# Constants waited for later in two linear attentions, and squares of two norms taken by groups inside loops

## The chip, the cores and the metric

The kernel runs on one core of a Trainium2 chip. The metric is the device time of one execution in microseconds, the median of several. Five engines run side by side, each with its own instruction stream, and synchronise by semaphores: TensorE (PE in the profile: matmuls), VectorE (DVE), ScalarE (ACT), GpSimd (POOL), and SyncE (SP), which here issues the transfers.

## The reference

Two layers of a perceiver on `x` of shape (32, 64, 128), that is 2048 tokens of 128. Each step adds to the residual: `x = x + step(layernorm(x))`. Layer 0 has cross attention to a context of 1601 rows, a linear attention with rotary positions, and a feed-forward; layer 1 has cross attention, a linear attention and a mixture of experts. The parts that the change touches, in short:

```python
# linear attention, layer 0: rope(q), rope(k), v = x @ W + b, without a softmax; layer 1 the same with each row of scores normalised
out = einsum(scores, v) @ Wo + bo
# feed-forward of layer 0
rmsnorm(x, w) = x * rsqrt(mean(x * x) + 1e-5) * w
h = x + rmsnorm(attention(x) @ wo, attn_norm_w)            # causal, 16 heads of 8
dense = h + rmsnorm((silu(h @ w1) * (h @ w3)) @ w2, ff_norm_w)
sparse = rmsnorm(two best of eight experts(x), moe_norm_w)
out = dense + sparse
```

## The kernel before

The tokens lie in SBUF as 16 tiles (`NT`) of 128 tokens in `x_tok`, handled in 4 groups (`NG`) of 4 tiles (`GT`). Each part of the network is one or more blocks; a block ends when all engines have ended it, and the next then starts on all of them. Inside a block each engine's order is written out by hand, and semaphores link them.

Two lanes of PSUM banks link TensorE to its consumers: `Fill` waits until a bank is free and writes it, `Take` waits until it is full, reads it and frees it. `vl` is emptied by VectorE and `sl` by ScalarE. Before its first use, the consumer marks each bank as free by small instructions on scratch.

`Norm` (from L92) is the layer norm. `begin` takes statistics of the four tiles of a group on VectorE (L104, L105) and adds a small constant to four variances (L109, a 4-element instruction per partition). ScalarE takes the root (L130). `finish` takes the reciprocal (L114) and scales the four tiles (L116), counting each in `nm.ready`. ScalarE takes all four roots in `nm.scalar` before it copies anything for the projection.

In `linear_attention_0` SP issues ten transfers of weights and biases (L644 to L649, counted in `consts`). GpSimd, TensorE, ScalarE and VectorE each wait for all ten. GpSimd then forms `xb`, the residual plus the output bias, of all 16 tiles (L654); it is used by TensorE in `output` (L707) and guards the writing of `x_tok` by ScalarE (L730). TensorE transposes the normalised tiles of a group (L665), ScalarE copies them to `xnT` (L732), TensorE projects (L674), VectorE adds the biases out of PSUM (L748) and applies the rotary positions (L753, L760, L763). The stages of the four groups are skewed against each other. `linear_attention_1` has the same start (constants L826 to L831, L837, L848, L926, L857, L943), but ScalarE does not wait for the constants there.

The feed-forward of layer 0 is four blocks: routing, experts, causal attention and `feed_forward`. In `causal_attention` a loop over three groups and a last group written out form scores, exponentials, values and the output projection, which VectorE copies to `t.proj` (L1747). ScalarE first copies the next but one group's input (L1684), then takes the exponentials (L1666), whose input comes from GpSimd (L1552).

`Rms` (from L1243) is the norm without a mean. `squares` is one ScalarE instruction per tile with a sum (L1271), VectorE makes the mean of a group (L1258), ScalarE the root (L1276), VectorE the reciprocal (L1262) and the scaling (L1264). In `feed_forward` ScalarE runs `rms_a.scalar` on `t.proj` (16 squares, with the root of group g behind the squares of group g + 1), VectorE adds the input (L1857), TensorE transposes, ScalarE copies to `hT` (L1838). The sparse norm's roots follow. Then TensorE, ScalarE and VectorE loop over four groups: four gates (L1844) and four products (L1865) from eight matmuls (L1819), the down projection (L1825), and its copy to `ffn` (L1866). After the loop come the 16 squares of `ffn`, roots, scalings and the addition to `x_tok` (L1872). GpSimd adds `x_tok` and `h` to the sparse part meanwhile (L1796, L1799).

Of the kernel before, what the change touches and what calls it, by code (L numbers as in the profile page):

```python
# [13 lines left out]
ALU = mybir.AluOpType  # L14
# [578 lines left out]
def linear_attention_0(nc, io, x_tok, ident):  # L593
# [4 lines left out]
    with ExitStack() as stack:  # L598
# [119 lines left out]
        def _(act):  # L718
            take = Take(act, sl)
            act.wait_ge(consts, 16 * N_CONSTS)  # L720
# [52 lines left out]
def linear_attention_1(nc, io, x_tok, ident, moe_sems):  # L773
# [5 lines left out]
    with ExitStack() as stack:  # L779
# [54 lines left out]
        @block.gpsimd  # L834
        def _(pool):
            pool.wait_ge(consts, 16 * N_CONSTS)
            pool.tensor_tensor(xb[:, :, :], x_tok[:, :, :], under(bo[:, :], NT), ALU.add).then_inc(xb_ready, 1)  # L837

        @block.tensor
        def _(pe):  # L840
            v, s = Fill(pe, vl), Fill(pe, sl)
            pe.wait_ge(consts, 16 * N_CONSTS)
# [9 lines left out]
            def project(g):  # L852
                pe.wait_ge(nm.ready, GT * (g + 1))
                turn(lambda c: nm.xn[:, GT * g + c, :])
                s.wait_emptied()
                for n in range(GT * g, GT * (g + 1)):
# [73 lines left out]
        def _(dve):  # L930
            take, step = Take(dve, vl), Chain(dve, chain)
            for _ in range(vl.banks):
                dve.memset(ones[:, :], 1.0).then_inc(vl.free, 1)
                dve.wait_ge(vl.free, _ + 1)
            dve.wait_ge(consts, 16 * N_CONSTS)
            nm.vector(dve, x_tok, step)
# [306 lines left out]
class Rms:  # L1243
# [8 lines left out]
    def vector(self, dve, src, gain, step, after=lambda g: None):  # L1252

        for g in range(NG + 1):
            if g < NG:
                part = slice(GT * g, GT * (g + 1))
                dve.wait_ge(self.sq_ready, GT * (g + 1))
                dve.tensor_scalar(self.var[:, part], self.var[:, part], 1.0 / D, RMS_EPS, ALU.mult, ALU.add).then_inc(self.var_ready, 1)  # L1258
            if g > 0:
                part = slice(GT * (g - 1), GT * g)  # L1260
                dve.wait_ge(self.std_ready, g)
                step(dve.reciprocal(self.rstd[:, part], self.std[:, part]))  # L1262
                for c in range(part.start, part.stop):
# [1294 lines left out]
```

## Time and profile before

| | us |
|---|---|
| median of 3 runs | 1814.92 |
| lowest and highest | 1809.66, 1819.16 |
| the profiled execution | 1824.18 |
| its span in the profile | 1822.3 |
| busy: PE, DVE, ACT, POOL | 1527.7, 1224.4, 784.1, 537.2 |

The span runs from the first to the last instruction of the profiled execution. Places in it: linear attention 0 from about 213 to 283, routing to attention from 283 to 532, `feed_forward` from 532 to 609, cross attention of layer 1 from 609 to 1606, linear attention 1 from 1606 to 1708, the mixture of experts to the end. The granted clock is that of TensorE: 1.0 is 2.4 GHz and 0.5 is 1.2 GHz. A timeline row has the start, the duration (over all instructions merged in it, "x4" being four), the engine and line, and in brackets the idle time before it with what released it. Starts and ends of neighbours on one engine can overlap by a tenth of a microsecond.

### The profile page before, as it was taken

Reading aid. Unit: us, or ns where it says so; the run is one execution under the profiler, and the core shown is the slowest. Engines: PE = TensorE matmul, PEld = TensorE weight load, DVE = VectorE, ACT = ScalarE, POOL = GpSimd, SP = SyncE. Lnnn points to the kernel's source line nnn. Section 1 sums busy time; section 2 is a strip of 40 time slices with the busy share of each in tenths; the row PEclk is TensorE's granted clock in tenths of the full one; section 3 lists DMA queues with packets and bytes.
Section 4 is the critical chain, followed back from the end, with each engine's and each line's share of the span. In section 5 each row is a group of like instructions: output and inputs, shape, how many; then the busy total and the mean of one; then the engine's idle time right before and its main releaser. Section 6 shows DMA issues by size and latency. Waiting matters only on the chain. (4 is left out here: it accounts for less than half of the span.)

```text
span 1822.3 us, 55595 instructions
## 1 busy us (share of the span) xinstructions
PE 1527.7 (84%) x23067; PEld 1055.0 (58%) x23067; DVE 1224.4 (67%) x3859; ACT 784.1 (43%) x1082; POOL 537.2 (29%) x344
## 2 busy tenths in 40 slices
PE   5887676987769369999999999999999999858637
PEld 3555454654545227667676666767667676634427
DVE  4455474678843658788888888888888878456413
ACT  2233212233333226555665655656565565511214
POOL 0001000014411136354453534445353444000044
PEclk8899886998869789999999999999999999979669
DMA  7797002000000412121222212122131211000275
GB/s 282 270 340 294 14 1 65 0 1 1 0 1 0 171 67 96 59 102 62 93 81 74 99 59 98 61 93 91 64 102 60 94 65 68 3 10 1 72 252 185
DMA packets 62821, 161.66 MB, mean 89 GB/s; under 512 B 12914, under 2 KB 33045, under 8 KB 62240
## 3 DMA queue, kind: packets, MB, share of 16 engines
q1 hardware_dynamic: 61088, 155.23, 24.2%
q8 instruction: 170, 2.79, 0.6%
q0 software_dynamic: 1504, 3.17, 0.5%
q14 instruction: 59, 0.48, 0.1%
HBM read 112.80 MB, written 6.66 MB: 66 GB/s over the span
## 5 line engine op out<-in xcount | busy, mean ns | idle before, releaser
L2324 ACT ACTIVATE xa_prob<-xa_ps_e,xa_key_fill 128x1024 f32<-128x1024 f32 (+1 forms) x416 | 458.5, 1113 | 366.4 <-PE xa_ps_e L2201 364.4
L2361 DVE CUSTOM_DVE_ANT_0 xa_junk<-xa_ps_s,xa_fill_row 128x512 f32<-128x512 f32 x768 | 490.4, 688 | 72.0 <-PE xa_ps_s L2163 33.8
L2201 PE MATMUL xa_ps_e<-xa_qb,xa_keys 64*128 64x128 bf16 x9984 | 349.3, 217 | 9.0 <-DVE xa_qb L2385 8.3
L2201 PEld LDWEIGHTS xa_ps_e<-xa_qb,xa_keys 64*128 64x128 bf16 x9984 | 289.6, 95 | 115.1 <-issue 52.3
L2214 PE MATMUL xa_ps_o<-xa_prob,xa_vals 128*32 128x192 f32 (+1 forms) x3328 | 203.9, 333 | 0.5 <-ACT xa_prob L2324 0.4
L2163 PE MATMUL xa_ps_s<-xa_keys,xa_qb_top 64*128 64x512 bf16 x768 | 148.0, 382 | 22.5 <-DVE xa_tops L2361 11.6
L2078 POOL TENSOR_TENSOR xa_k_rest<-xa_kf,xa_k_part 128x1601 f32<-128x1601 f32 x32 | 103.5, 3234 | 180.7 <-ACT xa_k_part L2300 180.7
L2142 PE MATMUL xa_ps_s<-xa_ctxT,xa_wkT 128*128 128x512 f32 (+1 forms) x256 | 123.1, 570 | 28.7 <-DMA xa_ctxT<-in_ctxT 28.7
L2108 POOL TENSOR_SCALAR xa_fill_row<-xa_mask_row 128x1601 f32<-128x1601 uint8 x32 | 48.9, 1529 | 311.1 <-DVE xa_top_parts L2378 298.4
L2347 DVE SCALAR_TENSOR_TENSOR xa_kf<-xa_ps_s,xa_bk,xa_mask_row 128x512 f32<-128x512 f32 (+1 forms) x128 | 80.6, 632 | 68.5 <-PE xa_ps_s L2142 68.2
L2148 PE MATMUL xa_ps_s<-xa_wvT,xa_ctxT 128*128 128x128 f32 (+1 forms) x832 | 124.6, 289 | 0.0
L2217 PEld LDWEIGHTS xa_ps_o<-xa_prob,xa_vals 128*32 128x32 f32 (+1 forms) x3328 | 108.4, 110 | 26.8
L2217 PE MATMUL xa_ps_o<-xa_prob,xa_vals 128*32 128x64 f32 (+1 forms) x3328 | 122.6, 219 | 0.0
L2148 PEld LDWEIGHTS xa_ps_s<-xa_wvT,xa_ctxT 128*128 128x128 f32 (+1 forms) x832 | 99.0, 187 | 22.3 <-DVE xa_vals L2396 8.4
L2083 POOL TENSOR_TENSOR xa_k_part<-xa_k_rest,xa_k_part 128x1601 bf16<-128x1601 f32 x32 | 104.1, 3253 | 22.1 <-issue 14.5
L2214 PEld LDWEIGHTS xa_ps_o<-xa_prob,xa_vals 128*32 128x32 f32 (+1 forms) x3328 | 70.9, 109 | 47.5 <-issue 31.5
L443 ACT ACTIVATE xa_prob<-xa_ps_s,xa_shift 128x512 f32<-128x512 f32 x64 | 37.2, 593 | 103.9 <-DVE xa_shift L474 103.9
L2395 DVE COPY xa_vals<-xa_ps_s 128x384 f32<-128x384 f32 (+1 forms) x128 | 61.3, 479 | 24.1 <-PE xa_ps_s L2148 22.0
L1545 POOL TENSOR_TENSOR attn_keys<-attn_kT,ffn_own 128x2048 f32<-128x2048 f32 x4 | 23.0, 5748 | 179.7 <-DVE attn_kT L1723 179.7
L325 PE MATMUL xa_ps_s<-xa_ctxT,xa_fold 128*64 128x512 f32 (+1 forms) x256 | 57.5, 599 | 19.0 <-DMA xa_ctxT<-in_ctxT_by_chunk 13.8
L2142 PEld LDWEIGHTS xa_ps_s<-xa_ctxT,xa_wkT 128*128 128x128 f32 x256 | 40.4, 194 | 51.5 <-issue 26.9
L2163 PEld LDWEIGHTS xa_ps_s<-xa_keys,xa_qb_top 64*128 64x128 bf16 x768 | 37.2, 93 | 50.1 <-DVE xa_tops L2361 44.5
(354 smaller groups left out, 2404.3 us busy)
## 6 DMA issues: line engine op xcount, KB each, us to landing
xa_keys<-xa_k_part SPq DMA_DIRECT2D x384, 100.1 KB, 2.5
xa_ctxT<-in_ctxT_by_chunk SPq DMA_DIRECT2D x16, 1601.0 KB, 9.8
xa_ctxT<-in_ctxT SPq DMA_DIRECT2D x32, 800.5 KB, 4.8
xa_ctx<-in_ctx SPq DMA_DIRECT2D x32, 768.0 KB
moe_weights<-in_L_ffn_w SPq DMA_DIRECT2D x23, 578.0 KB, 5.6
xa_mask_row<-in_mask_row SPq DMA_DIRECT2D x32, 200.1 KB, 5.3
xa_vals<-in_vals_row SPq DMA_DIRECT2D x2, 1664.0 KB, 11.7
moe_sorted_x<-moe_empty_row SPq DMA_DIRECT2D x1, 2967.0 KB
```

Source lines behind the costliest of these rows:

```text
L2078: pool.tensor_tensor(k_rest[:, :], kf[:, :], k_part[0][:, :], ALU.subtract).then_inc(rest_ready, 1)
L2083: pool.tensor_tensor(k_part[2][:, :], k_rest[:, :], k_part[1][:, :], ALU.subtract).then_inc(part_ready[2], 1)
L2142: pe.matmul(out[:, 0:w], wk[:, :], ctxT[x % 2][:, c:c + w], start=True, stop=True).then_inc(s_full, 1)
L2148: last = pe.matmul(out[0:r, (j % 4) * D:(j % 4 + 1) * D], ctxT[x % 2][:, j * P:j * P + r], wv[:, :], start=True, stop=True)
L2163: pe.matmul(ps_s[:, (k + t) % BANKS, 0:w], flat(qb_top[x % 2][rows, a, :, :]), keys[x % 3][rows, a, c:c + w], start=True, stop=True).then_ ...
L2201: last = pe.matmul(ps_e[0:r, k % 2, t, a * P:(a + 1) * P], keys[b % 3][rows, a, j * P:j * P + r], flat(qb[b % 2][i][rows, a, :, :]), start ...
L2214: pe.matmul(ps_o[32 * k:32 * k + 32, 0:3 * S], vals[b % 2][0:r, j, k, :], p[0:r, 3 * S * k:3 * S * (k + 1)], start=(j == 0), stop=(j == NC ...
L2217: last = pe.matmul(ps_o[32 * k:32 * k + 32, 3 * S:4 * S], vals[b % 2][0:r, j, 4 + k, :], p[0:r, (A_HEADS + k) * S:(A_HEADS + k + 1) * S], ...
L2324: act.activation(prob[u % 3][0:r, :], flat(ps_e[0:r, k % 2, :, :]), ACT.Exp, bias=key_fill[0:r, b, j:j + 1], scale=SCALE).then_inc(e_free, 1)
L2347: dve.scalar_tensor_tensor(out=kf[:, c:c + w], in0=src[:, 0:w], scalar=bk[:, 0:1], in1=mask_row[x % 2][:, c:c + w], op0=ALU.add, op1=ALU.m ...
L2361: dve.tensor_tensor_reduce(spare[:, 0:w], src[:, 0:w], fill_row[:, c:c + w], 1.0, -3.0e38, ALU.add, ALU.max, tops[:, PAIRS * t + a, piece: ...
L2395: dve.tensor_copy(dst[:, :, 0:4, 0:3 * HD], src[:, :, 0:cut].rearrange("p j (k d) -> p j k d", k=4))
```

## The change

In both linear attentions VectorE runs the norm before it waits for the constants, TensorE waits for them at its first projection, ScalarE (layer 0) does not wait for them, and GpSimd's `xb` waits for all sixteen normalised tiles. `Rms` is split into `mean` and `scale`. The attention norm's tiles belong to the feed-forward's common data (`t.rms_attn`), and the squares of groups 0 to 2 are taken in the attention loop, those of group 3 behind the first root. The feed-forward's loop is written out on ScalarE and VectorE; the squares of `ffn` of group g - 1 stand behind the second gate of group g; groups 0 and 1 are scaled and added before the last tile group is copied. The edits in `linear_attention_1` are those shown for layer 0, without ScalarE's.

```diff
@@ linear_attention_0, GpSimd @@
             pool.wait_ge(consts, 16 * N_CONSTS)
+            pool.wait_ge(nm.ready, NT)
             pool.tensor_tensor(xb[:, :, :], x_tok[:, :, :], under(bo[:, :], NT), ALU.add).then_inc(xb_ready, 1)
@@ TensorE @@
             v, s = Fill(pe, vl), Fill(pe, sl)
-            pe.wait_ge(consts, 16 * N_CONSTS)
...
                 s.wait_emptied()
+                if g == 0:
+                    pe.wait_ge(consts, 16 * N_CONSTS)
                 for n in range(GT * g, GT * (g + 1)):
@@ ScalarE @@
             take = Take(act, sl)
-            act.wait_ge(consts, 16 * N_CONSTS)
@@ VectorE @@
+            nm.vector(dve, x_tok, step)
             dve.wait_ge(consts, 16 * N_CONSTS)
-            nm.vector(dve, x_tok, step)
@@ Rms @@
-    def vector(self, dve, src, gain, step, after=lambda g: None):
-
-        for g in range(NG + 1):
-            if g < NG:
-                part = slice(GT * g, GT * (g + 1))
-                dve.wait_ge(self.sq_ready, GT * (g + 1))
-                dve.tensor_scalar(self.var[:, part], self.var[:, part], 1.0 / D, RMS_EPS, ALU.mult, ALU.add).then_inc(self.var_ready, 1)
-            if g > 0:
...
+    def mean(self, dve, g):
+        part = slice(GT * g, GT * (g + 1))
+        dve.wait_ge(self.sq_ready, GT * (g + 1))
+        dve.tensor_scalar(self.var[:, part], self.var[:, part], 1.0 / D, RMS_EPS, ALU.mult, ALU.add).then_inc(self.var_ready, 1)
+
+    def scale(self, dve, src, gain, step, g):
+        part = slice(GT * g, GT * (g + 1))
+        dve.wait_ge(self.std_ready, g + 1)
+        step(dve.reciprocal(self.rstd[:, part], self.std[:, part]))
+        for c in range(part.start, part.stop):
+            dve.scalar_tensor_tensor(out=src[:, c, :], in0=src[:, c, :], scalar=self.rstd[:, c:c + 1], in1=gain,
+                                     op0=ALU.mult, op1=ALU.mult).then_inc(self.ready, 1)
 
     def squares(self, act, src, g):
-        for c in range(GT * g, GT * (g + 1)):
-            act.activation(self.sq[:, c, :], src[:, c, :], ACT.Square, accum_out=self.var[:, c:c + 1]).then_inc(self.sq_ready, 1)
+        for c in range(GT):
+            n = bass.ds(g * GT + c, 1) if not isinstance(g, int) else slice(g * GT + c, g * GT + c + 1)
+            act.activation(self.sq[:, n, :], src[:, n, :], ACT.Square, accum_out=self.var[:, n]).then_inc(self.sq_ready, 1)
...
-    def scalar(self, act, src):
-        for g in range(NG + 1):
-            if g < NG:
-                self.squares(act, src, g)
-            if g > 0:
-                self.roots(act, g - 1)
@@ Ffn0, and feed_forward @@
-        self.rms_sparse = Rms(m, "rms_sparse")
+        self.rms_sparse, self.rms_attn = Rms(m, "rms_sparse"), Rms(m, "rms_attn")
...
-        rms_a, rms_m, rms_f = Rms(m, "rms_attn"), t.rms_sparse, Rms(m, "rms_ff")
+        rms_a, rms_m, rms_f = t.rms_attn, t.rms_sparse, Rms(m, "rms_ff")
@@ causal_attention, ScalarE, end of group_steps @@
                 take(lambda bank: act.activation(oT[:, :], bank, ACT.Copy))
+                if not is_last:
+                    act.wait_ge(vl.free, it * VT + (v_at("wo") + vl.banks))
+                    t.rms_attn.squares(act, t.proj, it)
@@ feed_forward, ScalarE @@
-            rms_a.scalar(act, t.proj)
+            rms_a.roots(act, 0)
+            rms_a.squares(act, t.proj, NG - 1)
+            for g in range(1, NG):
+                rms_a.roots(act, g)
...
-            with act.Fori(0, NG) as it:
-                take.enter(it, ST)
+            for g in range(NG):
                 for f in range(NF):
                     take(lambda bank: act.activation(gate[:, f, :], bank, ACT.Silu))
-                take.leave(NG)
+                    if g > 0 and f == 1:
+                        act.wait_ge(vl.free, g * VT + vl.banks)
+                        rms_f.squares(act, ffn, g - 1)
+            for g in range(NG - 1):
+                rms_f.roots(act, g)
             act.wait_ge(vl.free, NG * VT + vl.banks)
-            rms_f.scalar(act, ffn)
+            rms_f.squares(act, ffn, NG - 1)
+            rms_f.roots(act, NG - 1)
@@ feed_forward, VectorE @@
-            rms_a.vector(dve, t.proj, t.attn_gain[:, :], step, add_xn)
-            rms_m.vector(dve, t.sparse, t.moe_gain[:, :], step)
...
+            for g in range(NG + 1):
+                if g < NG:
+                    rms_a.mean(dve, g)
+                if g > 0:
+                    rms_a.scale(dve, t.proj, t.attn_gain[:, :], step, g - 1)
+                    add_xn(g - 1)
+            for g in range(NG):
+                rms_m.mean(dve, g)
+            for g in range(NG):
+                rms_m.scale(dve, t.sparse, t.moe_gain[:, :], step, g)
 
             def add_rest(g):
+                rms_f.scale(dve, ffn, t.ff_gain[:, :], step, g)
+                dve.wait_ge(rest_ready, 1)
                 dve.wait_ge(rms_f.ready, GT * (g + 1))
                 dve.tensor_tensor(x_tok[:, part(g), :], ffn[:, part(g), :], rest[:, part(g), :], ALU.add).then_inc(x_ready, 1)
 
-            with dve.Fori(0, NG) as it:
-                take.enter(it, VT)
-                for f in range(NF):
...
-            rms_f.vector(dve, ffn, t.ff_gain[:, :], step, add_rest)
+            for g in range(NG):
+                for f in range(NF):
+                    dve.wait_ge(sl.free, g * ST + (NG + f + 1 + sl.banks))
+                    take(lambda bank: dve.tensor_tensor(hidden[:, f, :], gate[:, f, :], bank, ALU.mult))
+                if g == NG - 1:
+                    for early in range(NG - 1):
+                        rms_f.mean(dve, early)
+                    add_rest(0)
+                    add_rest(1)
+                take(lambda bank: dve.tensor_copy(ffn[:, part(g), :], bank.rearrange("p (c d) -> p c d", c=GT)))
+            for g in range(2, NG):
+                if g == NG - 1:
+                    rms_f.mean(dve, g)
+                add_rest(g)
             dve.wait_ge(x_ready, NG)
```

## Rows read from the trace of the kernel before

**Rows 1.** The page of the profiled execution, its first line.

```profile
span 1822.3 us, 55595 instructions
```

**Rows 2.** Windows: busy us and count by engine, granted TensorE clock, DMA share, GB/s.

```profile
212.80:227.20 14.40, 0.00 (x0) 0.00 (x0) 7.22 (x26) 2.02 (x6) 4.50 (x1) 0.64 0.15 42
...
227.20:237.20 10.00, 6.35 (x12) 3.37 (x13) 7.86 (x36) 0.90 (x3) 0.00 (x0) 0.50 0.00 0
...
609.20:1606.20 997.00, 933.49 (x19048) 658.79 (x19048) 775.02 (x2742) 554.59 (x493) 417.94 (x258) 0.98 0.23 80
```

**Rows 3.** Timeline, linear attention 0: start, duration, engine, line, [idle before, releaser].

```profile
213.17 0.18 DVE L739 MEMSET la_scratch<- 128x1 f32 x2 [1.99 <-PEq L148]
...
219.68 4.50 POOL L654 TENSOR_TENSOR la_xb<-all_x_tok,la_bo 128x2048 f32<-128x2048 f32 x1 [48.39 <-DMA la_own<-in_own_head_scaled]
...
219.70 0.87 DVE L104 BATCH_NORM_STATS2 la_ln_parts<-all_x_tok 128x6 f32<-128x128 f32 x4 [6.34 <-DMA la_own<-in_own_head_scaled]
...
221.02 3.18 DVE L109 TENSOR_SCALAR la_ln_var<-la_ln_stats 128x4 f32<-128x4 f32 x1
...
225.42 0.17 DVE L109 TENSOR_SCALAR la_ln_var<-la_ln_stats 128x4 f32<-128x4 f32 x1
...
231.94 5.49 PE L674 MATMUL la_vector_lane<-la_wqkv,la_xnT 128*128 128x384 f32 x8 [3.61 <-ACT la_xnT L732]
...
232.52 1.11 DVE L116 TENSOR_SCALAR la_xn<-all_x_tok,la_ln_stats,la_ln_rstd 128x128 f32<-128x128 f32 x4
...
238.06 1.29 DVE L753 TENSOR_TENSOR la_cross<-la_qkv,la_rope 128x512 f32<-128x512 f32 x2
```

**Rows 4.** Timeline, linear attention 1, the start of its norm on VectorE.

```profile
1612.10 0.87 DVE L104 BATCH_NORM_STATS2 la_ln_parts<-all_x_tok 128x6 f32<-128x128 f32 x4 [5.24 <-DMA la_own<-in_own_head]
...
1613.41 3.17 DVE L109 TENSOR_SCALAR la_ln_var<-la_ln_stats 128x4 f32<-128x4 f32 x1
```

**Rows 5.** Timeline, start of the feed-forward, VectorE and ScalarE.

```profile
532.48 0.56 DVE L1852 MEMSET ff_scratch<- 128x1 f32 x5 [0.37 <-PEq L1506]
...
535.34 1.28 ACT L1276 ACT_TABLE_LOAD   x1
...
536.87 0.18 DVE L1262 RECIPROCAL ff_rms_attn_rstd<-ff_rms_attn_std 128x4 f32<-128x4 f32 x1 [1.35 <-ACT ff_rms_attn_std L1276]
```

**Rows 6.** Timeline, feed-forward: a gate inside the loop, and the end.

```profile
565.40 0.60 ACT L1844 ACTIVATE ff_gate<-ff_scalar_lane 128x512 f32<-128x512 f32 x1 [1.12 <-PE ff_scalar_lane L1819]
...
591.09 0.69 DVE L1865 TENSOR_TENSOR ff_hidden<-ff_gate,ff_vector_lane 128x512 f32<-128x512 f32 x1 [1.03 <-PE ff_vector_lane L1819]
...
595.89 0.69 DVE L1866 COPY ff_ffn<-ff_vector_lane 128x512 f32 x1 [4.11 <-PE ff_vector_lane L1825]
...
596.61 0.31 ACT L1271 ACTIVATE ff_rms_ff_sq<-ff_ffn 128x128 f32<-128x128 f32 x1 [5.78 <-DVE ff_ffn L1866]
...
597.99 0.17 DVE L1258 TENSOR_SCALAR ff_rms_ff_var<-ff_rms_ff_var 128x4 f32<-128x4 f32 x1 [1.41 <-ACT ff_rms_ff_sq L1271]
...
600.60 0.18 DVE L1262 RECIPROCAL ff_rms_ff_rstd<-ff_rms_ff_std 128x4 f32<-128x4 f32 x1 [1.35 <-ACT ff_rms_ff_std L1276]
...
608.10 0.69 DVE L1872 TENSOR_TENSOR all_x_tok<-ff_ffn,ffn_sparse 128x512 f32<-128x512 f32 x1
```

**Rows 7.** Attention: timeline of VectorE and GpSimd, then a line's view (min/median/max ns).

```profile
455.31 0.68 DVE L1723 COPY attn_kT<-attn_vector_lane 128x512 f32<-128x512 f32 x1
...
455.48 1.90 POOL L1552 TENSOR_TENSOR attn_scores<-attn_scores,attn_max 128x1024 f32<-128x1024 f32 x1 [0.55 <-DVE attn_max L1712]
...
L1545 DVE TENSOR_TENSOR attn_keys<-attn_kT,ffn_own x12: 2279/3496/5777, 403.9 to 496.1; 128x2048 f32<-128x2048 f32 x12
```

**Rows 8.** Timeline of the attention loop, VectorE's copy and ScalarE behind it.

```profile
442.98 0.69 DVE L1747 COPY ffn_proj<-attn_vector_lane 128x512 f32 x1 [3.02 <-PE attn_vector_lane L1643]
...
444.31 0.63 ACT L1684 ACTIVATE attn_xnT<-ffn_xnT 128x512 f32 x1
...
450.07 1.06 ACT L1666 ACTIVATE attn_exps<-attn_scores 128x1024 f32<-128x1024 f32 x1 [5.13 <-POOL attn_scores L1552]
```

More of the change, by code:

```diff
@@ L841, in _ @@
             v, s = Fill(pe, vl), Fill(pe, sl)
-            pe.wait_ge(consts, 16 * N_CONSTS)
             grams_ready = {}
@@ L855, in project @@
                 s.wait_emptied()
+                if g == 0:
+                    pe.wait_ge(consts, 16 * N_CONSTS)
                 for n in range(GT * g, GT * (g + 1)):
@@ L934, in _ @@
                 dve.wait_ge(vl.free, _ + 1)
+            nm.vector(dve, x_tok, step)
             dve.wait_ge(consts, 16 * N_CONSTS)
-            nm.vector(dve, x_tok, step)
             def heads(ap):
@@ L1250, in __init__ @@
             m.sem(name + "_" + s) for s in ("sq_ready", "var_ready", "std_ready", "ready"))
-    def vector(self, dve, src, gain, step, after=lambda g: None):
-        for g in range(NG + 1):
-            if g < NG:
-                part = slice(GT * g, GT * (g + 1))
-                dve.wait_ge(self.sq_ready, GT * (g + 1))
-                dve.tensor_scalar(self.var[:, part], self.var[:, part], 1.0 / D, RMS_EPS, ALU.mult, ALU.add).then_inc(self.var_ready, 1)
-            if g > 0:
[L1260 to L1263, printed above, removed]
-                    dve.scalar_tensor_tensor(out=src[:, c, :], in0=src[:, c, :], scalar=self.rstd[:, c:c + 1], in1=gain,
-                                             op0=ALU.mult, op1=ALU.mult).then_inc(self.ready, 1)
-                after(g - 1)
+    def mean(self, dve, g):
[9 more added lines that the diff above has]
+                                     op0=ALU.mult, op1=ALU.mult).then_inc(self.ready, 1)
     def squares(self, act, src, g):
-        for c in range(GT * g, GT * (g + 1)):
-            act.activation(self.sq[:, c, :], src[:, c, :], ACT.Square, accum_out=self.var[:, c:c + 1]).then_inc(self.sq_ready, 1)
+        for c in range(GT):
+            n = bass.ds(g * GT + c, 1) if not isinstance(g, int) else slice(g * GT + c, g * GT + c + 1)
+            act.activation(self.sq[:, n, :], src[:, n, :], ACT.Square, accum_out=self.var[:, n]).then_inc(self.sq_ready, 1)
     def roots(self, act, g):
@@ L1857, in add_xn @@
                 dve.tensor_tensor(h[:, part(g), :], t.proj[:, part(g), :], t.xn[:, part(g), :], ALU.add).then_inc(h_ready, 1)
-            rms_a.vector(dve, t.proj, t.attn_gain[:, :], step, add_xn)
-            rms_m.vector(dve, t.sparse, t.moe_gain[:, :], step)
-            with dve.Fori(0, NG) as it:
-                take.enter(it, VT)
-                for f in range(NF):
-                    dve.wait_ge(sl.free, it * ST + (NG + f + 1 + sl.banks))
-                    take(lambda bank: dve.tensor_tensor(hidden[:, f, :], gate[:, f, :], bank, ALU.mult))
-                take(lambda bank: dve.tensor_copy(ffn[:, bass.ds(it * GT, GT), :], bank.rearrange("p (c d) -> p c d", c=GT)))
-                take.leave(NG)
-            dve.wait_ge(rest_ready, 1)
+            for g in range(NG + 1):
[8 more added lines that the diff above has]
+                rms_m.scale(dve, t.sparse, t.moe_gain[:, :], step, g)
             def add_rest(g):
+                rms_f.scale(dve, ffn, t.ff_gain[:, :], step, g)
+                dve.wait_ge(rest_ready, 1)
                 dve.wait_ge(rms_f.ready, GT * (g + 1))
                 dve.tensor_tensor(x_tok[:, part(g), :], ffn[:, part(g), :], rest[:, part(g), :], ALU.add).then_inc(x_ready, 1)
-            rms_f.vector(dve, ffn, t.ff_gain[:, :], step, add_rest)
+            for g in range(NG):
[12 more added lines that the diff above has]
+                add_rest(g)
             dve.wait_ge(x_ready, NG)
```

1 line of the change is left out of this document (added).

## The prediction

> **What bounds the kernel now.** I read the page first: one core, a profiled execution of 1824.18 us whose span is 1822.3 us [rows 1]. Its chain of waits ends in the last stage and touches none of the edited lines, so it cannot price the change. The stages run one behind the other, each closed by all engines, so a microsecond gained inside one brings everything behind it forward; the windows by stage show the largest, 997 us of cross attention at a granted clock of 0.98, which the diff leaves alone [rows 2]. I therefore went to the timelines of the four places that the diff touches and asked in each which wait ends last.
>
> In the first linear attention TensorE has no matmul for over 14 us [rows 2]: VectorE fills its scratch at 213.17, waits 6.34 us for the last of ten constants, starts the norm at 219.70, and then a 4-element addition takes 3.18 us where its twin takes 0.17 us [rows 3]. It ends at 224.20, and GpSimd's bias addition, which started at 219.68 and lasts 4.50, ends at 224.18. So that step is held by GpSimd, not by its own work. The second linear attention has the same picture: 5.24 us of waiting and 3.17 us for the 4-element step [rows 4]. In the feed-forward, ScalarE has eight squares and a table load in front of the first root, and at the end all sixteen squares are taken after the last tile [rows 5, 6].
>
> **Linear attention 0.** Only the norm stands in front of the projection, and it reads no constant. Without the wait VectorE starts at about 213.36, which is 6.34 us earlier. GpSimd's addition moves behind the norm's last tile, so the step of 3.18 us becomes one of 0.17: 3.0 us. Every later norm step keeps its distance, since each is released by VectorE or by a root on ScalarE, whose own wait also goes. What is late next: the projection's first matmul started at 231.94, behind the last root and one copy [rows 3]. 9.34 us earlier is 222.6. The constants' last transfer has landed by 219.68, as that is when GpSimd was released, so the wait that the diff puts in front of the matmul is met 2.9 us before it is reached; if they land later than that margin, the excess is lost. SP's ten transfers are not moved. Gain 9.3 us.
>
> GpSimd now starts when the last normalised tile is done, 233.63 less 9.34 = 224.3, and ends near 228.8. The residual matmul that needs it came at 256.9 on the old scale, 247.6 on the new: 19 us spare, and nothing else is queued on GpSimd. What it meets on VectorE is the four additions that read PSUM and one SBUF operand, then at 238.06 less 9.34 = 228.7 the rope product, with both operands in SBUF [rows 3]. The attention shows both kinds beside a GpSimd operation: a copy out of PSUM takes its usual 0.68 us inside a GpSimd subtraction, while the keys' product, two SBUF operands, ranges from 2.28 to 5.78 us [rows 7]. The PSUM additions go at zero, the product at 0.1 us (228.8 less 228.7). Ends: a gain of nothing, since no wait is taken away from them; a loss of up to 4.5 us, the whole operation, if every VectorE instruction were held as the 4-element one was.
>
> The Trainium skill ("SBUF — State Buffer", Who interferes with whom) says that a VectorE instruction with two SBUF inputs contends with a GpSimd instruction that reads SBUF, that one with at most one SBUF input outside the 2-port modes does not, and that the loser blocks fully. The trace agrees with all three (3.18 against 0.17 us, 0.68 us undisturbed, 5.78 against 2.28 us). By that rule alone the rope product would pay until GpSimd ends, the same 0.1 us.
>
> **Linear attention 1.** The same edits, except that ScalarE never waited for constants here. 5.24 + 3.17 - 0.17 = 8.2 us [rows 4]. GpSimd's addition then lies beside copies out of PSUM, the undisturbed kind.
>
> **TensorE's clock in both.** The first eight projection matmuls ran at a granted clock of 0.50, which is the 1.2 GHz level, after those 14 us without matmuls, and took 5.49 us [rows 2, 3]. After the change the pause is shorter but they still come after a few transposes and another pause. I take the same clock. Were it at 2.4 GHz, half of 5.49, 2.7 us, is the most that TensorE could give back per stage; a stretch at 1.2 GHz that falls a few microseconds later costs as much. I keep +/-2.7 in each stage for the range and zero in the sum.
>
> **Squares of the attention norm, moved into the attention loop.** Twelve of sixteen are now taken three times four, after the projection's copy on VectorE, which ends at 443.67. A group of four takes 1.4 us until VectorE sees it (596.61 to 597.99) [rows 6]. Behind them on ScalarE are the xnT copy (end at 444.94) and the first exponential, which sat idle 5.13 us for GpSimd until 450.07 [rows 8]. The copy ends 1.9 us later at most and the exponential is not touched, so three times nothing. Should the new order force an extra table load at 1.28 us [rows 5], it fits as well; TensorE wants the xnT copy only after it has issued the next scores. The dynamic addresses add register work that the trace does not show; the nearest row, a copy with one dynamic address, takes 0.63 us [rows 8], so even doubled squares stay inside 5.13. Ends: 0 and 1 us a group.
>
> **Front of the feed-forward.** VectorE is primed at 533.04 (532.48 + 0.56), averages at once, and ScalarE loads its table at 533.3 and not at 535.34; the first reciprocal moves from 536.87 to 534.75 [rows 5]. The remaining four squares follow the first root and end at about 535.95, before the second reciprocal at 536.8. From there VectorE's own work per group, root to addition, binds as before. Gain 2.1 us, passed on to the first projection matmul. What is next is VectorE's sparse norm in front of the first hidden product: four scalings without averages between them, slightly shorter than before, so it is no new bound. Unrolling the two loops I cost at nothing: hidden products and gates follow TensorE's matmuls with no gap of their own, and three silu table loads that lay in ScalarE's pauses vanish from there for no gain.
>
> **Squares of the ffn norm in the loop.** They sit behind gate 1 of the next group, which leaves 1.12 us before gate 2 [rows 6]. Four squares occupy ScalarE for about 1.2 us, so gate 2 may start 0.1 us late; TensorE writes two gate banks ahead and does not see it. Ends: 0 and 0.2 us a group, three groups.
>
> **Tail.** Before: last hidden product at 591.09 to 591.78, copy at 595.89, squares from 596.61, first reciprocal at 600.60, last addition ends at 608.79 [rows 6]. After, on the same scale: averages at 591.8, table load 592.0 to 593.3, root, reciprocal of group 0 at 593.55. Each scaled and added group takes 2.0 us (600.60 to 608.79 is four of them, 8.19), so VectorE is free at 597.6 and only then copies the last tile, 1.7 us later than the matmuls allow: 598.3. ScalarE squares it until 599.7, VectorE does group 2 until 600.3, averages, waits for the root (0.5 us), and the last group ends at 602.7. Gain 608.79 - 602.7 = 6.1 us. If the root were late or the scaling slower by the port, 1 us less; if group 2 and the last group overlap better, 0.5 us more.
>
> The Trainium skill ("ScalarE: Activation LUTs", What ACT_TABLE_LOAD costs) gives 2.66 us for a switch of tables, the load and a drain behind it. In the trace the load of 1.28 us ends at 536.62 and the reciprocal, with the root of group 0 between them, starts at 536.87, so 0.25 us hold both; the trace does not agree. By the page the tail would gain 4.7 us and not 6.1.
>
> **Sum.** 9.3 + 8.2 + 2.1 + 6.1 = 25.7 us. The profiled execution would go from 1824.2 to 1798.5, its span from 1822.3 to 1796.6. The runs shown have a median of 1814.92, 9.3 below the profiled one, with nothing in these stages to scale; I subtract the same: 1789.2 us.
>
> **Rivals.** (A) GpSimd's addition holds the PSUM readers too. For: the 4-element step was held for its full rest. Against: the copy at 0.68 us. The four additions or copies would start 4.5 us late; two banks are already full then, so about 3.8 us per stage reach the end. 25.7 - 7.6 = 18.1, 1796.8 us. (B) The parts in the feed-forward and attention bring nothing, because squares or roots in the new order make ScalarE late again. For: ScalarE takes up three new duties between gates and exponentials. Against: the idle times above. 25.7 - 8.2 = 17.5, 1797.4 us. (C) The change does not do what it says in the linear attentions: the projection reaches the constants before they land. For: the margin of 2.9 us rests on one landing. The later landing would have to exceed 2.9 + 9.3 to eat it all. Half of it gone gives 1798 us. (D) Slower: the granted clock in the 997 us of cross attention. It stands at 0.98 with TensorE busy for 933 us [rows 2]; everything enters it 19.6 us earlier, which can lay 1.2 GHz stretches otherwise. At 0.94 it would take 997 x 0.98 / 0.94 = 1039, 42 us more, and the result would be 1831 us. It decides for slower by over 0.5% from 35 us on, a mean clock under 0.947.
>
> **How the numbers follow.** Forecast 0.80; A 0.07; B 0.05; C 0.04; D 0.02; 0.02 for losses together that leave under 9 us. The likeliest is the forecast: 1789.2. The range takes the clock at both ends (+/-5.4), the spread of a median of runs that lie 9.5 us apart (about +/-4), and A to C: 1780 to 1800. 0.5% of the time, 9.1 us, is about what a measurement of this kernel can tell from no change. Faster by more: 0.95; within: 0.03; slower: 0.02.
>
> **What would show it.** In the trace after: VectorE's norm starts within 0.3 us of its fill in both linear attentions, no 4-element step over 0.2 us, first projection matmul 9.3 and 8.2 us nearer to the stage's start. First reciprocal of the feed-forward 2.1 us earlier against its stage's start, stage shorter by 8.2 us in all. Wrong would be: a GpSimd addition over 4.6 us or a VectorE operation of 0.56 us stretched beside it (A); a gap in front of exponentials or gates (B); TensorE released by a transfer at the projection (C); a mean clock off 0.98 in the long stage (D).

## The result and the profile after

The changed kernel takes 1787.81 us in the median of four runs (1786.2 to 1789.68), the kernel before 1817.04 on the same chip. The ratio is 0.9839 with an interval of 0.9812 to 0.9867, which is 24 to 34 us less; the forecast was 1789.2 us and 25.7 us less. (It started from 1814.92, the median of three runs of the kernel before; this comparison has a fourth.) In a second comparison the ratio was 0.9858 (0.9828 to 0.9888). The first line of the profile's page after the change:

```profile
span 1787.9 us, 55555 instructions
```

The profiled executions differ by 34.4 us, more than the medians. A table of the stages says where; each stage runs from its first transfer or first small instruction to that of the next.

| stage | before | after | difference | forecast |
|---|---|---|---|---|
| cross attention 0 | 213.10 | 206.67 | -6.4 | 0 |
| linear attention 0 | 70.60 | 63.67 | -6.9 | -9.3 |
| routing, experts, attention | 248.71 | 248.54 | -0.2 | 0 |
| feed_forward | 76.86 | 69.02 | -7.8 | -8.2 |
| cross attention 1 | 997.19 | 998.18 | +1.0 | 0 |
| linear attention 1 | 99.71 | 86.01 | -13.7 | -8.2 |
| mixture of experts | 116.13 | 115.81 | -0.3 | 0 |

Cross attention 0 is the same code. Over the thirteen profiles of this study it took between 203.2 and 213.1 us whatever the kernel, so its 6.4 us are not the change's.

The timeline of linear attention 0, which answers to [rows 3]:

```profile
206.67 0.35 SPq L644 DMA_DIRECT2D la_wqkv<-in_L_attn_Wq  x1
...
206.96 0.87 DVE L104 BATCH_NORM_STATS2 la_ln_parts<-all_x_tok 128x6 f32<-128x128 f32 x4
...
208.28 0.17 DVE L109 TENSOR_SCALAR la_ln_var<-la_ln_stats 128x4 f32<-128x4 f32 x1
...
208.53 1.28 ACT L130 ACT_TABLE_LOAD   x1 [1.40 <-DVE la_ln_var L109]
...
216.19 4.91 PE L676 MATMUL la_vector_lane<-la_wqkv,la_xnT 128*128 128x384 f32 x8 [3.63 <-ACT la_xnT L733]
...
217.95 0.56 DVE L749 TENSOR_TENSOR la_qkv<-la_vector_lane,la_bqkv 128x384 f32<-128x384 f32 x1
...
218.03 4.52 POOL L655 TENSOR_TENSOR la_xb<-all_x_tok,la_bo 128x2048 f32<-128x2048 f32 x1 [53.17 <-DVE la_xn L116]
...
219.16 0.56 DVE L749 TENSOR_TENSOR la_qkv<-la_vector_lane,la_bqkv 128x384 f32<-128x384 f32 x1 [0.65 <-PE la_vector_lane L676]
...
221.74 1.96 DVE L754 TENSOR_TENSOR la_cross<-la_qkv,la_rope 128x512 f32<-128x512 f32 x2
```

The norm starts 0.3 us after the stage's first transfer is issued, the 4-element step is back at 0.17 us, and the first projection matmul is released by ScalarE's copy and not by a transfer. It comes 9.52 us after the stage's start, 18.84 before: 9.32 less. GpSimd's addition now lies beside the projection's bias additions. The first of them starts 0.08 us ahead of it; the second, at 219.16, starts inside it and takes the usual 0.56 us too. It also lies beside the rope product, whose two instructions take 1.96 us where they took 1.29: 0.67 us for the collision. Linear attention 1, which answers to [rows 4]:

```profile
1586.08 0.33 SPq L827 DMA_DIRECT2D la_wqkv<-in_L_attn_w_qkvT  x1
...
1586.51 0.87 DVE L104 BATCH_NORM_STATS2 la_ln_parts<-all_x_tok 128x6 f32<-128x128 f32 x4
...
1587.83 0.17 DVE L109 TENSOR_SCALAR la_ln_var<-la_ln_stats 128x4 f32<-128x4 f32 x1
...
1595.73 4.64 PE L860 MATMUL la_vector_lane<-la_wqkv,la_xnT 128*128 128x384 f32 x8 [3.63 <-ACT la_xnT L929]
...
1597.57 4.51 POOL L839 TENSOR_TENSOR la_xb<-all_x_tok,la_bo 128x2048 f32<-128x2048 f32 x1 [68.68 <-DVE la_xn L116]
...
1598.69 0.56 DVE L946 COPY la_qkv<-la_vector_lane 128x384 f32<-128x384 f32 x1 [0.65 <-PE la_vector_lane L860]
```

9.65 us from the start to the first projection, 17.87 before: 8.22 less. The copy out of PSUM at 1598.69 starts inside GpSimd's addition and takes its 0.56 us. What was not forecast is the rest of the stage, from that matmul to the end: 81.84 us before and 76.36 after. Two windows over it, before and then after; the columns are those of [rows 2], the granted clock third from the end:

```profile
1624.33:1706.17 81.84, 68.18 (x308) 39.34 (x308) 48.94 (x91) 9.53 (x19) 0.00 (x0) 0.84 0.00 1
```

```profile
1595.73:1672.09 76.36, 61.42 (x308) 35.74 (x308) 48.94 (x91) 9.31 (x19) 4.51 (x1) 0.93 0.00 1
```

VectorE is busy for the same 48.94 us and TensorE has the same 308 matmuls, but the granted clock is 0.93 and not 0.84. As 1.2 GHz counts 0.5, I estimate from these two rows 0.16 x 2 x 81.84 = 26 us at the lower level before and 0.07 x 2 x 76.36 = 11 us after. One place where it shows is the same four projection matmuls, before and then after:

```profile
1654.11 2.93 PE L857 MATMUL la_vector_lane<-la_wqkv,la_xnT 128*128 128x384 f32 x4 [2.52 <-ACT la_xnT L926]
```

```profile
1624.53 1.56 PE L860 MATMUL la_vector_lane<-la_wqkv,la_xnT 128*128 128x384 f32 x4 [2.52 <-ACT la_xnT L929]
```

In the attention loop ScalarE now takes the squares between VectorE's copy and the next input, which answers to [rows 8]:

```profile
430.37 0.31 ACT L1272 ACTIVATE ffn_rms_attn_sq<-ffn_proj  x1 [3.20 <-DVE ffn_proj L1743]
...
431.67 1.28 ACT L1677 ACT_TABLE_LOAD   x1
...
432.96 0.63 ACT L1677 ACTIVATE attn_xnT<-ffn_xnT 128x512 f32 x1
...
436.58 1.06 ACT L1659 ACTIVATE attn_exps<-attn_scores 128x1024 f32<-128x1024 f32 x1 [2.98 <-POOL attn_scores L1545]
```

The table load, which before ran beside VectorE's copy (443.01 to 444.29), now follows the squares; 2.98 us are still idle in front of the exponential. The whole attention takes 132.43 us, 132.50 before.

The feed-forward, ScalarE and VectorE, which answers to [rows 5, 6]:

```profile
519.79 1.28 ACT L1277 ACT_TABLE_LOAD   x1 [0.47 <-DVE ffn_rms_attn_var L1258]
...
521.32 0.18 DVE L1263 RECIPROCAL ffn_rms_attn_rstd<-ffn_rms_attn_std 128x4 f32<-128x4 f32 x1 [1.54 <-ACT ffn_rms_attn_std L1277]
...
550.93 0.60 ACT L1842 ACTIVATE ff_gate<-ff_scalar_lane 128x512 f32<-128x512 f32 x1
...
576.51 1.28 ACT L1277 ACT_TABLE_LOAD   x1
...
576.83 0.69 DVE L1882 TENSOR_TENSOR ff_hidden<-ff_gate,ff_vector_lane 128x512 f32<-128x512 f32 x1 [1.03 <-PE ff_vector_lane L1815]
...
578.05 0.18 DVE L1263 RECIPROCAL ff_rms_ff_rstd<-ff_rms_ff_std 128x4 f32<-128x4 f32 x1 [0.31 <-ACT ff_rms_ff_std L1277]
...
582.17 0.68 DVE L1888 COPY ff_ffn<-ff_vector_lane 128x512 f32<-128x512 f32 x1
...
585.26 0.18 DVE L1263 RECIPROCAL ff_rms_ff_rstd<-ff_rms_ff_std 128x4 f32<-128x4 f32 x1 [0.27 <-ACT ff_rms_ff_std L1277]
...
586.72 0.69 DVE L1877 TENSOR_TENSOR all_x_tok<-ff_ffn,ffn_sparse 128x512 f32<-128x512 f32 x1
```

The first reciprocal comes 2.44 us after the stage's start, 4.46 before. Gate 2 starts at 550.93 behind four squares, in time. At the end the table load stands directly behind the last gate, before VectorE's average; the reciprocal follows at 578.05, and VectorE then never waits over 0.31 us until 587.41.

### The profile page after: what moved, and what is told of

Same layout as the page of the kernel before. It is cut to its first block and busy times, and to the rows that moved or that the text cites. A ratio compares the mean times of both kernels' runs of the same rounds, so it can differ in the third digit from the quotient of the medians.

```text
span 1787.9 us, 55555 instructions
## 1 busy us (share of the span) xinstructions
PE 1522.7 (85%) x23067; PEld 1052.7 (59%) x23067; DVE 1217.7 (68%) x3859; ACT 780.1 (44%) x1079; POOL 537.3 (30%) x344
## 5 line engine op out<-in xcount | busy, mean ns | idle before, releaser
L2166 PEld LDWEIGHTS xa_ps_s<-xa_wvT,xa_ctxT 128*128 128x128 f32 (+1 forms) x832 | 99.0, 187 | 22.3 <-DVE xa_vals L2414 8.4
L2413 DVE COPY xa_vals<-xa_ps_s 128x384 f32<-128x384 f32 (+1 forms) x128 | 61.3, 479 | 23.6 <-PE xa_ps_s L2166 21.6
```

What stands on the lines that cost most here:

```text
L2166: last = pe.matmul(out[0:r, (j % 4) * D:(j % 4 + 1) * D], ctxT[x % 2][:, j * P:j * P + r], wv[:, :], start=True, stop=True)
L2413: dve.tensor_copy(dst[:, :, 0:4, 0:3 * HD], src[:, :, 0:cut].rearrange("p j (k d) -> p j k d", k=4))
```

## The experiments

"First projection" and "rest" below are the time from a linear attention's start to its first projection matmul, and from there to its end. Single profiles carry these stage times; total times are given where several rounds were run.

**The linear attentions alone.** The kernel before with the diff's edits of `linear_attention_0` and `linear_attention_1`, nothing of attention and feed-forward.

> The kernel before with the edits of both linear attentions alone; the feed-forward and attention as before. Additive theory: the first projection matmul comes 9.5 us after the start of linear attention 0 and 9.7 us after that of linear attention 1 (18.8 and 17.9 before), which is 17.5 us less in all, and feed_forward stays at 76.9 us. Two theories for what lies behind the first projection in linear attention 1 (81.8 us before, 76.4 after, so 5.5 us more gain than forecast): if a shorter pause of TensorE gives a better clock for the rest of the stage, the rest is again about 76 us here and the gain in time about 22 us; if the clock falls as it happens from run to run, the rest lies anywhere between 75 and 83 us and the gain is nearer to 17.5 us.

Ratio 0.9902 (0.9877 to 0.9927), 17.8 us. First projections at 9.54 and 9.65 us, feed_forward 76.84 us, the rest of linear attention 1 76.41 us:

```profile
1606.49:1682.90 76.41, 61.46 (x308) 35.75 (x308) 48.98 (x91) 9.32 (x19) 4.51 (x1) 0.93 0.00 1
```

The gain of 5.5 us in that rest is thus no chance of one run, and it comes with the linear attention's edits. The gain in total time is 17.8 us with an interval of 13.3 to 22.3, which holds both forecasts, 17.5 and 22: the stage decides between them, the total does not. Cross attention 1 and the mixture of experts, the same code, were 3.3 and 1.6 us longer in this profile. In linear attention 0 the first eight projection matmuls took 5.49 us here, as before the change, and the rope product came 15.66 us after the stage's start and took 1.38 us.

**Attention and feed-forward alone.** The complement: the diff without the two linear attentions.

> The kernel before with the edits of attention and feed-forward alone; both linear attentions as before. Additive theory: feed_forward takes 69.0 us (76.9 before), attention stays at 132.5, gain in time 8 us. If squares in the attention loop or unrolled loops cost something that the change's other parts hide, feed_forward or attention is longer than in the changed kernel. The linear attentions have their first projection at 18.8 and 17.9 us from their start; by the theory that the pause sets the clock, the rest of linear attention 1 is near 81.8 us, by the theory of chance it varies by several us.

Ratio 0.9979 (0.9961 to 0.9996), 3.8 us with an interval of 0.7 to 7.1: the expected 8 us lie outside it. The stage itself is 67.41 us, 9.4 less, and attention 132.62. The time does not show all that the stage shows; where the difference went I could not place, as the other stages of this profile lie within 2 us of those before. The two halves add up to 21.6 us, and both together gave 25.8 us (20.3 to 31.2) in the same comparison. First projections 19.08 and 17.71, the rest of linear attention 1 81.31 us: without its edits, the old value.

**Both kernels again.**

> The changed kernel itself once more, for its stage times. First projections at 9.5 and 9.7 us, feed_forward 69.0 us, attention 132.4 us, all within 0.1 us, since no clock is in them or always the same. Theory of chance: the rest of linear attention 0 (54.2 us) and 1 (76.4 us) and cross attention 0 (206.7 us) come out otherwise by 2 to 6 us. Theory of the pause: they repeat within 1 us.

> The kernel before itself once more, for its stage times. First projections at 18.8 and 17.9 us, feed_forward 76.9 us. Theory of chance: the rest of linear attention 1 (81.8 us) and cross attention 0 (213.1 us, 6.4 more than in the changed kernel with the same code) differ by several us. Theory of the pause: the rest of linear attention 1 repeats at about 82 us.

The changed kernel: first projections 9.54 and 9.66 us, feed_forward 69.00, rest of linear attention 1 76.36 us. The kernel before: 18.99 and 18.04, 76.88, 81.86. For linear attention 1 these repeat to 0.2 us although the stage starts 4.5 us earlier in one of the pair than in the other (1581.63 and 1586.08), and 6.7 in the second pair. The theory of chance falls for linear attention 1. It stands for cross attention 0: 203.17 and 206.24 us here. Linear attention 0 lies between the two: before the change its rest repeats (51.76 and 51.77 us), after it the rest was 54.15 and is 53.21 us, with 4.91 and 4.49 us for the first eight projection matmuls.

**One edit of each linear attention at a time.**

```diff
 # wait_only, against the changed kernel, both linear attentions
             pool.wait_ge(consts, 16 * N_CONSTS)
-            pool.wait_ge(nm.ready, NT)
 # pool_only, against the changed kernel, both linear attentions
-            nm.vector(dve, x_tok, step)
             dve.wait_ge(consts, 16 * N_CONSTS)
+            nm.vector(dve, x_tok, step)
```

> The changed kernel, but GpSimd's bias addition in both linear attentions is again released by the constants alone. It then runs from about 6.6 to 11.1 us after the stage's start (5.6 to 10.1 in linear attention 1), beside the middle of the norm. If an instruction of the 2-port kind (the norm's additions and scalings) is held until GpSimd ends, the norm loses 4.0 to 4.5 us there: first projection at about 14 us in both, against 9.5 and 9.7 with both edits. If the two edits add up independently, it comes at 18.8 - 6.3 = 12.5 and 17.9 - 5.2 = 12.6.

```profile
211.64 5.29 DVE L116 TENSOR_SCALAR la_xn<-all_x_tok,la_ln_stats,la_ln_rstd 128x128 f32<-128x128 f32 x4
...
211.99 4.60 POOL L654 TENSOR_TENSOR la_xb<-all_x_tok,la_bo 128x2048 f32<-128x2048 f32 x1 [48.42 <-DMA la_own<-in_own_head_scaled]
...
219.10 4.49 PE L675 MATMUL la_vector_lane<-la_wqkv,la_xnT 128*128 128x384 f32 x8 [7.81 <-ACT la_xnT L732]
```

First projections at 13.71 and 13.26 us. Four scalings of the norm, issued as GpSimd began, take 5.29 us where they take 1.11: the collision does not go with the wait on the constants, it moves from the first 4-element step into the norm's scalings. (The expectation's "2-port kind" is the 2-port modes of the rule that the prediction quotes.) The two edits are not independent: the earlier norm alone gives 5.1 and 4.6 us, and a sum of separate shares would have given 6.3 and 5.2. The held time is 4.2 us of GpSimd's 4.6 here, not the 3.0 us of before.

> The changed kernel, but VectorE again waits for the constants in front of the norm in both linear attentions; GpSimd's addition stays behind the norm. Only the 3.0 us of the held 4-element step are gained: first projection at 15.8 and 14.9 us. What lies behind the first projection in linear attention 1: by the theory that it hangs on the length of the pause, between 76.4 and 81.8 us; if it hangs on how GpSimd and VectorE meet, 76.4.

```profile
213.25 0.87 DVE L104 BATCH_NORM_STATS2 la_ln_parts<-all_x_tok 128x6 f32<-128x128 f32 x4 [6.35 <-DMA la_own<-in_own_head_scaled]
...
214.57 0.17 DVE L109 TENSOR_SCALAR la_ln_var<-la_ln_stats 128x4 f32<-128x4 f32 x1
```

First projections at 15.84 and 15.31 us, the forecast 3.0 us for the first; in the second the constants landed 0.4 us later. The rest of linear attention 1 is 81.21 us, so how GpSimd and VectorE meet does not decide it. With wait_only, where GpSimd's addition lies in the norm, it is 76.31. What wait_only shares with the changed kernel is when TensorE's first transposes come, 4.90 us after the stage's start; in pool_only they come at 10.57.

**TensorE kept busy in front.**

```diff
+            def spin(n):
+                for _ in range(n):
+                    pe.matmul(idle[:, :], ident[:, :], flat(x_tok[:, 0:GT, :]), start=True, stop=True)
+
+            spin(4)
...
                 turn(lambda c: nm.xn[:, GT * g + c, :])
+                if g == 0:
+                    spin(3)
                 s.wait_emptied()
```

> The changed kernel, and in both linear attentions TensorE multiplies the identity with four tiles of the residual into an unused bank: four times at the start of the stage and three times behind the first transposes, so that it hardly pauses before the first projection. Theory that the pause sets the clock: the first eight projection matmuls take 3.1 us and not 4.6 to 4.9, VectorE then binds, and each stage is 1 to 2 us shorter; what it does to the rest of linear attention 1 (76.4 us) tells whether later 1.2 GHz stretches hang on the front too. Theory that only the time of the first projection matters: the rest is as before except for the front's 1.5 us. Time 2 to 4 us less than the changed kernel.

Ratio 0.9867 (0.9832 to 0.9902), no better than the changed kernel; the 2 to 4 us less that I expected did not come. The projection in linear attention 0, the rope product, and the window over the rest of linear attention 1:

```profile
214.84 0.66 PE L672 MATMUL la_scalar_lane<-all_ident,la_xn 128*128 128x128 f32 x4 [1.07 <-DVE la_xn L116]
...
219.59 1.56 PE L685 MATMUL la_vector_lane<-la_wqkv,la_xnT 128*128 128x384 f32 x4 [1.51 <-ACT la_xnT L742]
...
223.98 3.10 DVE L763 TENSOR_TENSOR la_cross<-la_qkv,la_rope 128x512 f32<-128x512 f32 x2
```

```profile
1596.04:1675.95 79.91, 65.68 (x308) 38.09 (x308) 48.76 (x91) 9.53 (x19) 4.51 (x1) 0.87 0.00 1
```

The first projection matmuls do run at 2.4 GHz (four in 1.56 us). But the rope product, which now starts earlier, collides longer with GpSimd: 3.10 us against 1.29, 1.8 us lost and not 0.67. Even so linear attention 0 is shorter, 61.72 us against 63.67 and 62.75 in the changed kernel's two profiles. But the rest of linear attention 1 takes 79.91 us at 0.87, and that stage 89.56 us against 86.01: with hardly a pause in front it has more 1.2 GHz than the changed kernel with a pause of 5.91 us. That a shorter pause by itself gives a better clock is refuted.

**The norm started later by 1.2, 2.4 and 4.8 us.**

```diff
+            for _ in range(1):        # 2, 4
+                step(dve.tensor_reduce(junk[:, :], x_tok[:, 0:8, :], X, ALU.max))
             nm.vector(dve, x_tok, step)
```

> The changed kernel with one VectorE maximum over eight tiles (about 1.2 us, of no use) ahead of the norm in both linear attentions. First projection 1.2 us later: 10.8 and 10.9 us. Behind it linear attention 1 has so far taken 76.3 us wherever the first transposes came within 5.9 us of TensorE's last work (four kernels) and 81.2 to 81.9 us where they came 11.6 us behind it or later (four kernels). Theory of a threshold in that pause: 76.3 again. Theory that each shift lays the 1.2 GHz stretches differently: any value from 76 to 82.

> The same with two such instructions, 2.4 us. First projection at 12.0 and 12.1 us. Threshold: the rest of linear attention 1 is 76.3 us, or 81 if the threshold lies under 8.2 us of pause. Theory of shifts: a value that does not lie in order between those of one and four instructions.

> The same with four such instructions, 4.8 us. First projection at 14.4 and 14.5 us, a pause of 10.6 us in front of the first transposes, near that of the kernel with only GpSimd's addition moved (11.6 us, rest 81.2). Threshold: 81 us, if it lies under 10.6. Theory of shifts: anything from 76 to 82.

The first transposes of linear attention 1 in late1, and the window over its rest:

```profile
1595.79 1.12 PE L853 MATMUL la_scalar_lane<-all_ident,la_xn 128*128 128x128 f32 x4 [7.16 <-DVE la_xn L116]
```

```profile
1600.53:1681.82 81.29, 67.75 (x308) 39.49 (x308) 48.96 (x91) 9.54 (x19) 4.51 (x1) 0.84 0.00 1
```

All profiles of linear attention 1, in us. "First transposes" is their time from the stage's start, the pause is TensorE's idle time in front of them:

| kernel | first transposes | pause before them | first projection | rest | clock in it |
|---|---|---|---|---|---|
| warm | 4.90 | 1.19 | 9.65 | 79.91 | 0.87 |
| after, and again | 4.91 | 5.91 | 9.65 | 76.36, 76.36 | 0.93 |
| la_only, tail | 4.90 | 5.91 | 9.65 | 76.41, 76.34 | 0.93 |
| wait_only | 4.90 | 5.91 | 13.26 | 76.31 | 0.93 |
| late1 | 6.17 | 7.16 | 10.91 | 81.29 | 0.84 |
| late2 | 7.42 | 8.42 | 12.16 | 80.88 | 0.84 |
| late4 | 9.92 | 10.93 | 14.67 | 81.58 | 0.84 |
| pool_only | 10.57 | 11.57 | 15.31 | 81.21 | 0.84 |
| ff_only | 13.01 | 14.02 | 17.71 | 81.31 | 0.84 |
| before, and again | 13.17, 13.34 | 14.17, 14.34 | 17.87, 18.04 | 81.84, 81.86 | 0.84 |

A delay of 1.2 us costs 1.2 + 4.9 us: this stage takes 92.20 us in late1 against 86.01. The first projection does not decide (13.26 us with the short rest, 10.91 with the long one), nor does GpSimd's addition. Four kernels, in five profiles, have their first transposes at 4.9 us behind a pause of 5.91 and the short rest; every other profile has a longer rest, with a pause shorter (warm) or longer than that. So I read the 5.5 us as a property of where the work lands, repeatable for one program and lost by a small shift. This is argued, not shown: that a longer pause alone brings the long rest fits every row but warm's, which also has extra matmuls, and no run separates the two readings. By what rule the landing chooses is open.

**Root, scaling and addition inside the loop.**

```diff
 # ScalarE, behind the four gates of loop group g
+                if g > 0:
+                    rms_f.roots(act, g - 1)
-            for g in range(NG - 1):
-                rms_f.roots(act, g)
 # VectorE, behind the four products of group g, in front of its copy
-                if g == NG - 1:
-                    for early in range(NG - 1):
-                        rms_f.mean(dve, early)
-                    add_rest(0)
-                    add_rest(1)
+                if g > 0:
+                    rms_f.mean(dve, g - 1)
+                    add_rest(g - 1)
```

Behind the loop, only the last group is left.

> The changed kernel with root, scaling and addition of ffn group g - 1 placed in loop group g, in the pause of ScalarE and VectorE under the down projection, so that only the last group is left behind the loop. Two table loads more per group on ScalarE (1.28 us each) in a pause of 4.5 us and more, 2.1 us on VectorE in a pause of 4.0. If VectorE's queue binds the tail, feed_forward is 1.3 us shorter than 69.0: 67.7. Rival: the silu load behind the root comes in front of the next gate and delays it, or the additions delay the copy; then it is as long as before or longer.

```profile
566.44 1.28 ACT L1277 ACT_TABLE_LOAD   x1
...
567.73 0.21 ACT L1277 ACTIVATE ff_rms_ff_std<-ff_rms_ff_var 128x4 f32<-128x4 f32 x1
...
567.95 1.28 ACT L1842 ACT_TABLE_LOAD   x1
...
572.30 0.60 ACT L1842 ACTIVATE ff_gate<-ff_scalar_lane 128x512 f32<-128x512 f32 x1 [3.06 <-PE ff_scalar_lane L1815]
...
583.07 0.69 DVE L1886 COPY ff_ffn<-ff_vector_lane 128x512 f32<-128x512 f32 x1 [1.33 <-PE ff_vector_lane L1821]
...
585.55 0.18 DVE L1263 RECIPROCAL ff_rms_ff_rstd<-ff_rms_ff_std 128x4 f32<-128x4 f32 x1 [0.27 <-ACT ff_rms_ff_std L1277]
...
587.00 0.69 DVE L1877 TENSOR_TENSOR all_x_tok<-ff_ffn,ffn_sparse 128x512 f32<-128x512 f32 x1
```

feed_forward takes 67.74 us, 1.28 less than 69.02, as expected. The clock is not in this: the first copy comes 14.98 us after the first projection matmul, as in the changed kernel, and from the end of the last product to the end of the last addition it is 8.62 us against 9.89. Both table loads fit in ScalarE's pause: the gate after them still waits for TensorE. From the start of the last copy to the end it is 4.6 us, with one group in it. Ratio 0.9822 (0.9792 to 0.9851), median 1787.74 against 1819.17 of its own kernel before. In total time it can't be told from the changed kernel; by its stage it is the best version of this study.

## Why the prediction was right, and where it was not

**The wait and the held step.** Right: 9.32 us against 9.34 and 8.22 against 8.2 in the first pair of profiles, 9.45 and 8.38 in the second. The argument carried because each term was the time in front of one named instruction, and because what came next, the constants at the projection, had a margin. That VectorE was held by GpSimd, read off 3.18 against 0.17 us, was confirmed by moving the collision: 5.29 against 1.11 us in wait_only.

**Rival A, GpSimd holding the PSUM readers.** It did not happen: the bias addition at 219.16 and the copy at 1598.69 start inside GpSimd's addition and take 0.56 us each. The row that the prediction argued from was weaker than it says, since that copy started at 455.31, 0.17 us ahead of the subtraction at 455.48 [rows 7]; the rows after the change are the evidence.

The rope product was priced at 0.1 us and cost 0.67. The step that failed is the start of that product, taken from the old distance: TensorE's projection ended its 1.2 GHz stretch sooner (4.91 us against 5.49), so the product came at 15.07 us from the stage's start and not at 15.6, and GpSimd's addition started at 11.36 where 11.2 was worked out. In la_only, where the matmuls took the old 5.49 us, it came at 15.66 and cost 0.09 us, the price of the prediction; in the changed kernel's second profile, with 4.49 us, it came at 14.66 and cost 1.10, and in warm 1.8. All of these agree with the rule quoted from the Trainium skill ("SBUF — State Buffer", Who interferes with whom): the product has two SBUF inputs, the undisturbed additions and copies at most one. The norm's 4-element step and its scalings read one tensor from SBUF and were held nevertheless (3.18 and 5.29 us), so it is that rule's other case, the 2-port modes, that they come under.

**TensorE's clock.** This is the step of the prediction that missed. I bounded it by the first eight matmuls, +/-2.7 us a stage, and put zero in the sum. The first eight gave 0.58 and 0.85 us, but the whole rest of linear attention 1 gave 5.5 us, outside the bound, and that of linear attention 0 took 2.4 us more, 0.67 of it the collision (1.4 and 1.10 in the second pair). That a stage's clock can change over its whole length was given no term. That the total came as close as it did is in part luck, because the misses partly cancel: 5.5 us more gain here, 2.4 less there, 1.3 less in the feed-forward's loop and 1.0 more in its tail leave 2.8, and 25.7 + 2.8 = 28.5 us stands beside the 29.3 us that the ratio gives.

**Squares in the attention loop.** Right: free, 132.43 us against 132.50; 2.98 of 5.13 us of idle time remain. The squares and the displaced table load took the rest.

**Front of the feed-forward.** 2.02 us against 2.1.

**Loop of the feed-forward.** Priced at nothing; it took 1.29 us more from the first projection matmul to the last product. Most of this is TensorE's clock. In the loop's first 6 us the granted clock was 0.50 against 0.65 before, and the first copy came 14.98 us after the first matmul, 14.01 before. The new loop's code is not the cause: in ff_only, pool_only and late4, with the same code, the clock in these 6 us is 0.76, the first copy comes after 13.3 to 13.4 us, and the stage takes 67.41, 67.37 and 67.36 us. So 1.6 us of this stage's 69.02 is the clock again, a term that the forecast left out here. From the first copy to the last product it is 30.20 us in every kernel with the new loop and 29.88 with the old one: these 0.3 us go with the code, and their cause I did not find.

**Tail.** 7.12 us against 6.1. From the end of the last product to the end of the last addition it is 9.89 us, 17.01 before. The mis-sized term is the table load: I placed it behind VectorE's average, at 592.0 on the old scale, as it stands in front of the first norm (519.79, behind the average at 519.54). Here it stood at 576.51, 0.9 us ahead of the average, directly behind the last gate. Why the one load waits and the other does not these runs do not show. Of the 2.66 us that the Trainium skill ("ScalarE: Activation LUTs", What ACT_TABLE_LOAD costs) gives for a switch of tables the trace shows the load's 1.28: the root starts at 577.81, 0.02 us behind it.

**The other rivals.** B did not occur: no gap in front of exponentials or gates. C did not: TensorE was released by ScalarE's copy, and the constants were there. D did not: cross attention 1 lies between 996.1 and 1001.2 us in all profiles, with the change and without, and its granted clock after the change is 0.98 as before.

## What to carry to other kernels

Price a wait at the front of a stage by the time to the one instruction that everything behind it needs, and name what that instruction meets next; this held to 0.2 us in both pairs of profiles. When a wait goes that had kept two engines apart or together, look where their operations meet afterwards: the collision of GpSimd with VectorE moved and cost more until both edits were made. In a stage whose matmuls come in bursts, keep several microseconds a stage for TensorE's clock over the whole stage, not only over its first matmuls, and do not credit an edit with them.

## What the runs showed of the hardware that was not expected

The rest of a stage with the same 308 matmuls took 76.3 or 81 us, at a granted clock of 0.93 or 0.84, and 76.31 to 76.41 us in all five profiles whose first transposes came at 4.9 us behind a pause of 5.91, though the stage began anywhere from 1581.6 to 1596.8 us; with a shift of 1.2 us it was 81.29. Why is open. Keeping TensorE busy with work of no use, so that its first matmuls ran at 2.4 GHz, left the rest of linear attention 1 slower than a pause of 5.91 us did: 79.91 against 76.36 us.
